# Four neighbouring tokens to a partition in the token transfers, and the last weighted sums spread over VectorE, ScalarE and GpSimd

**Profile.** How to read it: one execution, slowest core, us unless ns; L and a number is a source line. 1 busy time by engine, 2 the same in 40 slices (tenths; PEclk the granted TensorE clock), 3 DMA queues, 4 the chain that set the end, 5 groups by cost and what they waited for, 6 DMA issues and landing times.

```text
span 2862.3 us, 49102 instructions
## 1 busy us (share of the span) xinstructions
PE 2308.3 (81%) x15900; PEld 1958.4 (68%) x15900; DVE 2285.9 (80%) x3425; ACT 1909.8 (67%) x3640; POOL 2198.0 (77%) x1328
## 2 busy tenths in 40 slices
PE   4788888867787888889888888888897668888783
PEld 2687787845666766767676777676777368877782
DVE  6755555569999999999999999999999675555556
ACT  3344444448878879999999999999997324444441
POOL 1566666628889889999999999999999256666662
PEclk8899999979999999999999999999998779999997
DMA  7011111143333333333343333433333401111116
GB/s 227 12 41 41 40 41 39 41 141 92 102 92 101 93 95 101 108 103 110 101 109 105 108 106 105 105 108 106 103 110 105 147 10 41 40 41 40 41 39 191
DMA packets 155518, 249.13 MB, mean 87 GB/s; under 512 B 22194, under 2 KB 64082, under 8 KB 154578
## 3 DMA queue, kind: packets, MB, share of 16 engines
q1 hardware_dynamic: 136450, 202.92, 24.4%
q0 software_dynamic: 18464, 37.79, 5.0%
q10 hardware_dynamic: 432, 6.29, 0.5%
HBM read 213.36 MB, written 33.55 MB: 86 GB/s over the span
## 4 chain that ended last, share of the span: by engine, by line
PE 39%; DVE 16%; issue 15%; POOL 12%; ACT 10%; DMA 4%; another core or an unknown queue 4%; ACTq 1%; SPq 0%; POOLq 0%; DVEq 0%
PE bank L1302 11%; POOL buf L517 9%; PE bank L1323 9%; DVE buf L877 5%; PE bank L1498 5%; PE bank L1373 3%; DMA buf<-state_rows 3%; PE bank L1283 3%; PE bank L1473 3%; DVE X L764 2%; ACT over L1122 2%; ACT scaled L1155 2%; POOL buf L504 2%; DVE buf L864 2%
## 5 line engine op out<-in xcount | busy, mean ns | idle before, releaser
L517 POOL TENSOR_TENSOR buf<-buf 128x1024 f32<-128x1024 f32 x512 | 1199.8, 2373 | 65.5 <-PE bank L1498 37.3
L877 DVE TENSOR_TENSOR_SCAN buf<-over,bank 128x512 f32<-128x512 f32 x832 | 953.3, 1198 | 8.1 <-ACT over L1122 5.4
L1122 ACT ACTIVATE over<-wgu,negA 128x510 f32<-128x510 f32 x832 | 541.3, 709 | 59.1 <-DVE buf L877 58.7
L1302 PE MATMUL bank<-parts 128*128 128x256 f32 x3456 | 524.7, 297 | 61.0 <-issue 59.4
L1498 PE MATMUL bank<-id_sb,buf 128*128 128x128 f32 x4096 | 516.8, 280 | 6.0 <-POOL buf L517 5.9
L1498 PEld LDWEIGHTS bank<-id_sb,buf 128*128 128x128 f32 x4096 | 479.8, 145 | 55.7 <-issue 46.3
L1302 PEld LDWEIGHTS bank<-parts 128*128 128x128 f32 x3456 | 455.2, 196 | 84.2 <-issue 80.0
L466 POOL DMA_INDIRECT token_outputs<-buf,slot_out x288 | 298.4, 1036 | 260.3 <-ACT buf L1023 190.8
L736 DVE TENSOR_TENSOR buf<-buf,bank 128x512 f32<-128x512 f32 x288 | 196.7, 683 | 336.1 <-ACT buf L1017 208.6
L1155 ACT ACTIVATE scaled<-wd_sb,I 128x256 f32<-128x256 f32 x896 | 377.3, 498 | 22.1 <-PE bank L1473 22.0
L456 POOL DMA_INDIRECT buf<-token_rows,slot_token x288 | 303.2, 1053 | 96.6 <-issue 91.0
(11 more groups left out here) (168 smaller groups left out, 2981.0 us busy)
## 6 DMA issues: line engine op xcount, KB each, us to landing
buf<-state_rows SPq DMA_DIRECT2D x608, 256.0 KB, 3.3
token_rows<-buf SPq DMA_DIRECT2D x32, 256.0 KB, 2.3
wd_sb<-token_outputs SPq DMA_DIRECT2D x16, 512.0 KB, 4.5
buf<-token_outputs SPq DMA_DIRECT2D x16, 512.0 KB, 4.8
buf<-token_rows,slot_token POOLq DMA_INDIRECT x288
token_outputs<-buf,slot_out POOLq DMA_INDIRECT x288
out<-X SPq DMA_DIRECT2D x16, 256.0 KB, 3.6
wgu<-wgT ACTq DMA_DIRECT2D x1, 2048.0 KB, 9.4
```

The lines of the kernel that those rows point to most:

```text
L517: pool.tensor_tensor(hC[:, b, :].rearrange("p (c w) -> p c w", c=C), hs[:, b, :].rearrange("p (c w) -> p c w", c=C), Cs[:, b, :].unsqueeze ...
L877: V.tensor_tensor_scan(hs[:, b, w], dA[:, b, c, :, :].rearrange("p s t -> p (s t)"), source, 0.0, ALU.mult, ALU.add).then_inc(s[f"scan_don ...
L1122: ins = A.activation(dA[:, n % R, c, :, 1:], delta[r][:, c * W:(c + 1) * W].rearrange("p (s t) -> p s t", s=S)[:, :, 1:], ACT.Exp, scale=n ...
L1302: ins = M.matmul(bk[:, c * TP:(c + 1) * TP], w[:, b, cols], xx[:, b, :], start=(j == 0), stop=(j == 2))
```

**Old kernel.**

| what | value |
|---|---|
| median of 3 runs | 2864.48 us (2863.36 to 2864.88) |
| the profiled execution's own time | 2864.1 us |
| its span | 2862.3 us |
| PE busy | 2308.3 us (81%) |
| VectorE (DVE) busy | 2285.9 us (80%) |
| ScalarE (ACT) busy | 1909.8 us (67%) |
| GpSimd (POOL) busy | 2198.0 us (77%) |
| mean granted clock of TensorE | 0.945 |

**Computes.**

```python
x = x + 0.5 * ffn(layernorm(x))          # 8 experts, the 2 best of each token
x = x + attn(layernorm(x))               # mamba(x) + mamba(flip(x)), summed in that order
x = x + 0.5 * ffn(layernorm(x))

def ffn(x):                              # x: tokens x 128
    logits = x @ gate_w.T
    top_v, top_i = top_k(logits, 2)
    probs = softmax(top_v)
    # sum over the 2 experts e of a token: probs * (silu(x @ wg[e].T) * (x @ wu[e].T)) @ wd[e].T
```

**Patch.** Within a group, a partition now holds four tokens that are neighbours in time, where it held four tokens 128 apart. A partition's piece of a transfer is then one run of 2 KB in DRAM (x, the token rows, the output) or 4 KB (the pairs of expert outputs), where it was four runs of 512 B or 1 KB. `turn_norm` and `turn_gated` write their transposes to spread places so that time order comes back in the scan stage; `copy_gated` waits for both halves, and the token numbers of the routing (`dest1`) are computed by five instructions instead of one. In the last stage the eight weighted sums of a group are divided: VectorE does the four of the first choice and one of the second, ScalarE multiplies the other three rows by their weights in place, and GpSimd adds those three to X in one instruction.

```diff
+DVE_SECOND = 1
@@ SyncE
-                sp.dma_start(X[:, t0:t1, :], x[t0 * P:t1 * P, :].rearrange("(t p) d -> p t d", p=P)
-                             ).then_inc(s[f"loaded_x{j}"], DMA)
+                sp.dma_start(X[:, t0:t1, :].rearrange("p (g t) d -> p g t d", t=G),
+                             x[t0 * P:t1 * P, :].rearrange("(g p t) d -> p g t d", p=P, t=G)).then_inc(s[f"loaded_x{j}"], DMA)
...
-                sp.dma_start(xn_rows[g * G * P:(g + 1) * G * P, :].rearrange("(t p) d -> p t d", p=P),
+                sp.dma_start(xn_rows[g * G * P:(g + 1) * G * P, :].rearrange("(p t) d -> p t d", t=G),
...
-                return yt[bass.ds(g * (2 * G * P), 2 * G * P), :].rearrange("(t p k) d -> p t k d", p=P, k=2)
+                return yt[bass.ds(g * (2 * G * P), 2 * G * P), :].rearrange("(p t k) d -> p t k d", t=G, k=2)
...
                     if g >= 4:
                         sp.wait_ge(s["comb_done"], NG + g - 3)
+                        sp.wait_ge(s["comb_pool"], g - 3)
                     sp.dma_start(y_in[:, g % 4, :, :, :], y_rows(g)).then_inc(s[f"y_in{g % 4}"], DMA)
                 if g >= 3:
                     h = g - 3
                     sp.wait_ge(s["comb_done"], NG + h + 1)
-                    sp.dma_start(out[h * G * P:(h + 1) * G * P, :].rearrange("(t p) d -> p t d", p=P),
+                    sp.wait_ge(s["comb_pool"], h + 1)
+                    sp.dma_start(out[h * G * P:(h + 1) * G * P, :].rearrange("(p t) d -> p t d", t=G),
                                  X[:, h * G:(h + 1) * G, :]).then_inc(s["stored"], DMA)
@@ GpSimd, behind the second mixture
+            def add_second(g):
+                tiles = slice(g * G + DVE_SECOND, (g + 1) * G)
+                pool.wait_ge(s["comb_weighed"], g + 1)
+                pool.wait_ge(s["comb_first"], NG + g + 1)
+                pool.tensor_tensor(X[:, tiles, :], X[:, tiles, :], y_in[:, g % 4, DVE_SECOND:, 1, :],
+                                   ALU.add).then_inc(s["comb_pool"], 1)
@@ VectorE, routing
-                chain(V.tensor_scalar(dest1, dest_sb[:, :, :].rearrange("p t k -> p (t k)"), 1.0, None, ALU.add))
+                chain(V.tensor_scalar(part_of[:, 0:1], dest_sb[:, 0, 0:1], float(G - 1), None, ALU.mult))
+                for t in range(G):
+                    chain(V.tensor_scalar(dest1.rearrange("p (g t k) -> p g t k", t=G, k=2)[:, :, t, :],
+                                          dest_sb[:, :, :].rearrange("p (g t) k -> p g t k", t=G)[:, :, t, :],
+                                          part_of[:, 0:1], float(1 + 2 * t * (1 - P)), ALU.add, ALU.add))
@@ VectorE, last stage
-            def combine_group(g, b, k):
-                dve.wait_ge(s[f"y_in{b}"], (k + 1) * DMA)
-                combine(1, g, y_in[:, b, :, :, :])
+            def combine_last(g):
+                rows = y_in[:, g % 4, :, :, :]
+                dve.wait_ge(s[f"y_in{g % 4}"], (g // 4 + 1) * DMA)
+                for k, mine in ((0, range(G)), (1, range(DVE_SECOND))):
+                    for t in mine:
+                        at = g * G + t
+                        ins = V.scalar_tensor_tensor(out=X[:, at, :], in0=rows[:, t, k, :], scalar=wt[:, k, at:at + 1],
+                                                     in1=X[:, at, :], op0=ALU.mult, op1=ALU.add)
+                    ins.then_inc(s["comb_done" if k else "comb_first"], 1)
+                    if k == 0:
+                        dve.wait_ge(s["comb_first"], NG + g + 1)
@@ ScalarE
             def copy_gated(u):
+                act.wait_ge(s["gT_pe"], 2 * u + 2)
                 for h in range(2):
-                    act.wait_ge(s["gT_pe"], 2 * u + h + 1)
-                    A.activation(gat[:, h * W:(h + 1) * W], bank[6 + h], ACT.Copy).then_inc(s["gT_done"], 1)
+                    A.activation(gat.rearrange("p (k h q) -> p k h q", k=G * C, h=2)[:, :, h, :],
+                                 bank[6 + h].rearrange("p (k q) -> p k q", k=G * C), ACT.Copy).then_inc(s["gT_done"], 1)
...
+            def weigh_second(g):
+                act.wait_ge(s[f"y_in{g % 4}"], (g // 4 + 1) * DMA)
+                for t in range(DVE_SECOND, G):
+                    at = g * G + t
+                    ins = A.activation(y_in[:, g % 4, t, 1, :], y_in[:, g % 4, t, 1, :], ACT.Copy,
+                                       scale=wt[:, 1, at:at + 1])
+                ins.then_inc(s["comb_weighed"], 1)
@@ TensorE
-                    ins = M.transpose(bank[7][:, t * P:(t + 1) * P], xn4[:, t, :], id_sb[:, :])
+                    ins = M.transpose(bank[7].rearrange("p (q t) -> p t q", t=G)[:, t, :], xn4[:, t, :], id_sb[:, :])
...
+                    places = bank[6 + h].rearrange("p (t c k q) -> p c k q t", t=G, c=C, k=2)
                     for k in range(2 * C):
-                        ins = M.transpose(bank[6 + h][:, k * P:(k + 1) * P],
+                        ins = M.transpose(places[:, k % C, k // C, :, :],
                                           gat[:, h * W + k * P:h * W + (k + 1) * P], id_sb[:, :])
```

More of the change, by code:

```diff
@@ L302, in macaron_kernel @@
             xin3 st0 st1 st2 st3 turned_pe xhi_act xlo_dve whi_act wlo_dve gate_pe up_pe
-            silu_act hid_dve down_pe yo_act comb_done comb_first stored diff_done mask_done slots_done
+            silu_act hid_dve down_pe yo_act comb_done comb_first comb_weighed comb_pool stored diff_done mask_done slots_done
             experts_done expA_done dtp_zeroed diag_ready taps_spread taps_ready parts_ready skip_ready gT_pe gT_done BT_pe BT_done duT_pe duT_done scaled_done turned0 turned1 gated du_done dve_pre
@@ L544, in _ @@
             moe(1)
+            def add_second(g):
[4 more added lines that the diff above has]
+                                   ALU.add).then_inc(s["comb_pool"], 1)
+            for g in range(NG):
+                add_second(g)
         @block.vector
@@ L923, in _ @@
             moe(1)
-            def combine_group(g, b, k):
-                dve.wait_ge(s[f"y_in{b}"], (k + 1) * DMA)
-                combine(1, g, y_in[:, b, :, :, :])
+            def combine_last(g):
[9 more added lines that the diff above has]
+                        dve.wait_ge(s["comb_first"], NG + g + 1)
             for g in range(NG):
-                combine_group(g, g % 4, g // 4)
+                combine_last(g)
             dve.wait_ge(s["comb_done"], 2 * NG)
@@ L1223, in _ @@
             moe(1)
+            def weigh_second(g):
[5 more added lines that the diff above has]
+                ins.then_inc(s["comb_weighed"], 1)
+            for g in range(NG):
+                weigh_second(g)
         @block.tensor
```

**Forecast.** Bounds taken: the first quarter of x at the start, chained VectorE instructions in the routing, VectorE's weighted sums at the end. Terms -2 - 1 + 2 + 3 = +2 us gave 2866 us, range 2855 to 2876 us.

**Outcome.** The kernel needs nearly the same time, 0.25% more.

The changed kernel took 2873.1 us (median of 16 runs, 2869.97 to 2874.45), the kernel before 2865.35 us beside it: the ratio is 1.0025, with an interval of 1.0017 to 1.0032. It is slower by about a quarter of a per cent, 7.8 us. The profiled execution has a span of 2871.9 us, 9.6 us more than that of before.

The account below looks back on a forecast made before the run.

Parts of the forecast that it names:

- The end: Last stage: VectorE's sums and GpSimd's adds do not overlap, so sixteen groups take 38.4 us in place of 35.69 us: +3 us.
- the pace of the groups: Last stage: a group costs 1.4 us of VectorE, 0.9 us of GpSimd and about 0.1 us of handing over, 2.4 us.
- The strongest other side: Last stage: each handing over between VectorE and GpSimd costs 0.5 us, adding 6.4 us, ending at 2872 us; slower had 0.27.
- The routing: Routing of both mixtures: one chained VectorE instruction becomes five, about 0.26 us each; four more in two routings, +2 us.
- The start: Kernel start: 2 KB pieces bring the first quarter of x about 2 us earlier, of VectorE's 3.60 us idle: -2 us.
- The first loads of the outputs: First loads of expert outputs, in larger pieces: together -1 us, in the two places where an engine waits for them.
- The scan: Scan stage: spread transposes and the later copy of the gated product, priced by no row, counted 0 with a widened range.

**Why the prediction held in its range and missed where the time went.**

The main cause of the slowdown is two things that the change puts onto the path to the end: GpSimd's closing drain of 7.4 us, which ends 4.1 us after SyncE, the last of the other engines, is done, and five chained instructions in each routing in place of one, worth 2.4 us in the two routings together. Letting GpSimd stop four groups early took the ratio to the kernel before from 1.0025 to 1.0009 (1.0000 to 1.0018), moving the five instructions into idle time took it to 1.0010 (1.0001 to 1.0019), and both together, with the new layout and the sharing otherwise kept and on another chip, to 1.0000 (0.9990 to 1.0009). Some 3 us of the slowdown are not explained; they are taken up behind the list.

- **The time.** Forecast were 2866 us, from 2855 to 2876 us, and most likely no change; measured were 2873.1 us. The range held it. The ratio's interval, 1.0017 to 1.0032, lies mostly on the slower side of 0.2%, which had a chance of 0.27. The width of the range held the time, not the sum: the forecast change was +2 us, the measured one +7.8 us.
- **The end, +3 us forecast, +2.6 us measured, for another reason.** The forecast took the sums of VectorE and the adds of GpSimd to take turns, at 2.4 us a group, and that made the 3 us. They do take turns: the median sum is 341 ns, and one beside GpSimd's add of 1.09 us lasts up to 1086 ns. The Trainium skill, on the page "SBUF — State Buffer" in the section "SBUF: two separate sides", calls the port pair that the two engines share an exclusive lock, which a VectorE operation with two SBUF inputs needs when GpSimd reads SBUF, and for which the later of the two waits; the trace agrees for VectorE, with 1086 ns against 341 ns. But a group takes only 2.18 us, because the fifth sum still runs while GpSimd starts. Counted up to the moment when SyncE has seen the last store land, the end is even shorter by 1.5 us (40.7 us from the first load, where it was 42.2 us; with the sums shared on the old layout it was 41.5 us, with the new layout and the sums on VectorE alone 41.6 us). So the step that failed is the pace of the groups, and the match of +3 and +2.6 us is chance. What makes the end longer is the drain, which the forecast did not count: GpSimd now works until 2865.3 us, and its drain holds the closing barrier until 2871.7 us, while SyncE is done at 2867.6 us. With the last four groups summed by VectorE alone, the drain was as long but over before the last store, and the end fell from 45.0 to 41.7 us. With the sums shared on the old layout, the end was 45.5 us, again with 3.8 us of drain behind SyncE.
- **The strongest other side, slower by a costlier handing over.** It named 2872 us, close to the time measured, by a mechanism that did not occur: a group takes 2.18 us, where it took 2.23 us. That the number came close is chance.
- **The routing, +2 us forecast: right.** The five instructions hold the chain for 1.30 us against 0.26 us; the stretches of the two routings grew by 1.0 us (from the first statistics on) and 1.3 us. With them moved into idle time ahead, the first choice of experts came 50.7 us from the start and the second 45.8 us behind the scan, a little under the 51.5 and 46.2 us of before.
- **The start, -2 us forecast, -0.3 us measured.** This term was mis-sized most. The wait for the first quarter of x was taken to shrink by half with 2 KB pieces. It went from 3.60 to 3.31 us. The issue of the four loads did become quicker, 10.07 us before and 2.40 us after, so all four were under way by 6.2 us. The later quarters landed 2.7 us apart in place of 3.6 us, but only the first is waited for, and it landed just 0.3 us sooner; what it waited for was not tested.
- **The first loads of the outputs, -1 us forecast, about -0.5 us measured.** In the last stage the first sum began 3.4 us after the load's issue, where it was 4.0 us. Behind the first mixture the load landed sooner too (3.6 us after its issue, before 3.9 us), but VectorE's first sum began 4.0 us after the issue in both kernels, so nothing came of it.
- **The scan, counted as 0.** The spread transposes cost the same (median 273 ns before and after). ScalarE's copy of the gated product went from 580 to 594 ns and its waits ahead of it from 22.6 to 29.5 us in total. What of that reaches the end stays open: the kernel with GpSimd stopped early and the routing instructions moved was 1.0000 (0.9990 to 1.0009) of the kernel before, and 0.9991 (0.9982 to 1.0000) with the transposes and the copy put back as before as well (tokens are then scanned out of time order).

The terms that the traces show add up to about +4.6 us: -0.3 at the start, +1.0 and +1.3 in the two routings and +2.6 at the end, the first load of the last stage included. The medians differ by 7.8 us, with an interval of about 5 to 9 us. The rest, some 3 us, is not attributed: the changed kernel's profiled execution lost 2.9 us in the main loop of the first mixture, where four other kernels with the same loop took between 1.4 us less and 0.5 us more than the kernel before. In the kernel with the new layout and the sums on VectorE alone, the same terms add up to +1.1 us, where the medians differ by 2.8 us, so part of the rest may go with the layout; its interval of 1.4 to 6.6 us does not settle it.

**What to carry to other kernels.**

Look at what an engine does after its last instruction before giving it the last piece of work: a closing drain that was hidden becomes the end of the kernel. Let the engine with the long drain stop some groups early. Where two engines take turns, as VectorE's sums and GpSimd's adds did here, dividing the work between them gains little: with the sums shared on the old layout, 0.7 us of 42 up to SyncE's end. And an index computation that a new layout needs belongs where its engine idles, not in the chain behind the data.

**What the runs showed of the hardware.**

- GpSimd's closing drain ended 6.3 us after the engine's last instruction in all eight kernels traced, whether that was an add (a drain of 7.42 us in the records) or an indirect DMA (8.29 us); the record begins while the last instructions still run. The other engines add next to nothing: the closing drains of TensorE (2.0 us) and ScalarE (0.4 to 1.0 us) ended within 0.1 us of the engine's last instruction, VectorE's within 0.3 us.
- Pieces four times as long (512 B to 2 KB) raised the rate of the loads of x from 289 to 291 GB/s (8 to 20 us from the start) to 384 to 402 GB/s (10 to 16 us). In the last stage, where VectorE's sums set the pace, they changed little: up to 364 GB/s before and 370 GB/s after.
- The issue of one 512 KB load of the last stage took 507 ns (median) before, 432 ns with the layout alone, 458 ns with the sharing alone and 383 ns with both.
- A transpose of 128x128 takes 273 ns in the records (median) whether its output is written in a row or spread over a PSUM bank.
